# Second attention of a transformer pair: order of TensorE's work and use of three PSUM banks

### What does this kernel compute?

```python
def _L1_xattn_ref(x, latents, ...):            # x: context (64, 77, 128); latents: LN(x) (64, 128, 128)
    heads, dim_head = (16, 64)
    x = layer_norm(x, ln_m_g, ln_m_b)
    lat = layer_norm(latents, ln_l_g, ln_l_b)
    q = lat @ Wq
    kv = jnp.concatenate([x, lat], axis=1) @ Wkv    # 205 rows of keys and values
    k, v = jnp.split(kv, 2, axis=-1)
    ...
    dots = jnp.einsum('bhid,bhjd->bhij', q, k) * scale
    attn = jax.nn.softmax(dots, axis=-1)
    out = jnp.einsum('bhij,bhjd->bhid', attn, v)
    return out.transpose(0, 2, 1, 3).reshape(b, m, heads * dim_head) @ Wout
```

### What was edited?

The turned probabilities get one of banks 0, 1 and 2 by turn instead of bank 2 alone, and keys, values, queries and turned rows share these banks in a fixed plan. TensorE's list in each quarter becomes: scores; two turns behind one another (eight transposes); then keys, values, queries or turned rows, with the output projection in the third quarter; and the weighing last. The turns lag the exponentials by one more slot. ScalarE now copies the turned probabilities of slots 1, 3, 5, 7 (before: 3, 6, 7), VectorE the others. The lists of VectorE and ScalarE follow suit.

```diff
-        GB, VB, PT, NUM, SCORES = bank[0], bank[1], bank[2], bank[3], (bank[4:6], bank[6:8])
+        QUERIES, ROWS, NUM, SCORES = bank[0], bank[1], bank[3], (bank[4:6], bank[6:8])
+        KEYS = (bank[2], bank[1], bank[0], bank[1])
+        VALUES = (bank[2], bank[2], bank[2], bank[1])
+        TURNED = (bank[1], bank[2], bank[0], bank[2])
         Y = NUM[:, 0:P]
-        BY_ACT = (3, 6, 7)
...
             def step(late, n, t, p):
                 q = 1 - p
                 for d in range(4):
-                    if d == 1 and n is not None:
-                        low_queries(n, 1)
+                    if d == 2 and t is not None:
+                        scale_rows(t, q)
+                    if n is not None:
+                        keep_max(n, d)
+                    if d == 0 and late is not None:
+                        keep_probs(late, 6)
+                    if d and n is not None:
+                        keep_probs(n, 2 * d - 2)
+                    if d == 2 and t is not None:
+                        low_rows(t, q)
+                    if n is not None:
+                        invert(n, 2 * d)
                     if d == 3 and t is not None:
                         low_queries(t, 0)
-                    if d == 2 and t is not None:
-                        scale_rows(t, q)
+                        low_keys(t, 0)
+                    if d < 3 and n is not None:
+                        low_keys(n, d + 1)
                     if d == 2 and late is not None:
                         add(late)
                     if n is not None:
-                        keep_max(n, d)
-                    m, s = (late, 6) if d == 0 else (n, 2 * d - 2)
-                    if m is not None and s not in BY_ACT:
-                        keep_probs(m, s)
-                    if d < 3 and n is not None:
-                        low_keys(n, d + 1)
-                    if d == 3 and t is not None:
-                        low_keys(t, 0)
-                    if n is not None:
-                        invert(n, 2 * d)
-                    if m is not None and s + 1 not in BY_ACT:
-                        keep_probs(m, s + 1)
+                        invert(n, 2 * d + 1)
                     if d == 0 and t is not None:
                         normal_rows(t, q)
-                    if d == 2 and t is not None:
-                        low_rows(t, q)
-                    if n is not None:
-                        invert(n, 2 * d + 1)
+                    if d == 0 and n is not None:
+                        low_queries(n, 1)
                     if d == 2 and late is not None:
                         statistics(late)
...
             def step(late, n, t, p):
                 q = 1 - p
                 for d in range(4):
-                    if d == 1 and n is not None:
-                        high_queries(n, 1)
+                    if d == 2 and late is not None:
+                        keep_outputs(late, 1)
+                    if d == 2 and t is not None:
+                        high_rows(t, q)
+                    if d < 2 and late is not None:
+                        keep_probs(late, 5 + 2 * d)
+                    if d >= 2 and n is not None:
+                        keep_probs(n, 2 * d - 3)
+                    if n is not None:
+                        exponential(n, 2 * d)
                     if d == 3 and t is not None:
                         high_queries(t, 0)
-                    if d == 0 and late is not None:
-                        keep_values(late, 3)
-                    if d and n is not None:
-                        keep_values(n, d - 1)
-                    m, s = (late, 6) if d == 0 else (n, 2 * d - 2)
-                    if m is not None and s in BY_ACT:
-                        keep_probs(m, s)
-                    if d == 2 and t is not None:
-                        high_rows(t, q)
+                        high_keys(t, 0)
                     if d < 3 and n is not None:
                         high_keys(n, d + 1)
-                    if d == 3 and t is not None:
-                        high_keys(t, 0)
-                    if n is not None:
-                        exponential(n, 2 * d)
-                    if d == 1 and late is not None:
-                        keep_outputs(late, 1)
-                    if d == 3 and n is not None:
-                        keep_outputs(n, 0)
+                    if d == 0 and late is not None:
+                        keep_outputs(late, 0)
                     if n is not None:
                         exponential(n, 2 * d + 1)
-                    if m is not None and s + 1 in BY_ACT:
-                        keep_probs(m, s + 1)
+                        keep_values(n, d)
+                    if d == 0 and n is not None:
+                        high_queries(n, 1)
...
             def turn_probs(m, s):
 
                 pe.wait_ge(scaled, 8 * m + s + 1)
-                if s:
-                    kept(pe, m, s - 1)
-                else:
-                    kept(pe, m - 1, 7)
                 for k, (at, rows) in enumerate(BLOCKS):
                     for i in range(2):
-                        mm = pe.transpose(PT[0:rows, (2 * k + i) * P:(2 * k + i + 1) * P], probs[:, s % 4, i, at:at + rows], T["ident"][:, :])
+                        mm = pe.transpose(TURNED[s % 4][0:rows, (2 * k + i) * P:(2 * k + i + 1) * P], probs[:, s % 4, i, at:at + rows], T["ident"][:, :])
...
-                wait(pe, v_kept, 4 * n + j)
+                if j < 2:
+                    kept(pe, n - 1, 5 + 2 * j)
+                else:
+                    kept(pe, n, 1 if j == 2 else 4)
...
             def queries(n, c, p):
                 if c == 0:
                     pe.wait_ge(kv_ready, 2 * n + 2)
-                wait(pe, k_lo_ready, 4 * n + 2 * c)
+                    kept(pe, n - 1, 2)
+                else:
+                    kept(pe, n - 1, 6)
                 for i in range(4):
-                    mm = pe.matmul(GB[:, i * P:(i + 1) * P], T["wq"][:, 4 * c + i, :], kv[:, p, 0:P], start=True, stop=True)
+                    mm = pe.matmul(QUERIES[:, i * P:(i + 1) * P], T["wq"][:, 4 * c + i, :], kv[:, p, 0:P], start=True, stop=True)
                 mm.then_inc(q_done, 1)
 
             def keys(n, d, p):
                 if d == 0:
                     pe.wait_ge(kv_lo_ready, n + 1)
-                if d % 2:
-                    pe.wait_ge(k_lo_ready, 4 * n + d)
-                else:
-                    pe.wait_ge(q_lo_ready, 2 * n + d // 2 + 1)
+                    kept(pe, n - 1, 3)
+                elif d == 1:
+                    wait(pe, v_kept, 4 * n)
+                elif d == 2:
+                    pe.wait_ge(q_lo_ready, 2 * n + 2)
...
             def turn_rows(t):
                 pe.wait_ge(xn_ready, t + 1)
                 pe.wait_ge(cn_ready, t + 1)
-                wait(pe, k_lo_ready, 4 * t - 1)
-                pe.transpose(GB[:, 0:P], xn[:, :], T["ident"][:, :])
-                pe.transpose(GB[:, P:J], cn[:, :], T["ident"][0:S, 0:S]).then_inc(turned, 1)
+                kept(pe, t - 1, 0)
+                pe.transpose(ROWS[:, 0:P], xn[:, :], T["ident"][:, :])
+                pe.transpose(ROWS[:, P:J], cn[:, :], T["ident"][0:S, 0:S]).then_inc(turned, 1)
...
                 for d in range(4):
                     if n is not None:
                         scores(n, d)
-                    m, s = (late, 6) if d == 0 else (n, 2 * d - 2)
-                    if m is not None:
-                        turn_probs(m, s)
+                    if d == 1 and late is not None and n is not None:
+                        pe.wait_ge(v_kept, 4 * n + 1)
+                    if d >= 2 and n is not None:
+                        pe.wait_ge(v_kept, 4 * n + d)
+                    if d < 2 and late is not None:
+                        turn_probs(late, 5 + 2 * d)
+                    if d >= 2 and n is not None:
+                        turn_probs(n, 2 * d - 3)
+                    if d == 0 and late is not None:
+                        turn_probs(late, 6)
+                    if d and n is not None:
+                        turn_probs(n, 2 * d - 2)
+                    if d == 3 and t is not None:
+                        queries(t, 0, q)
+                        keys(t, 0, q)
                     if d == 2 and t is not None:
                         pe.wait_ge(kv_ready, 2 * t + 2)
                     if d < 3 and n is not None:
                         keys(n, d + 1, p)
-                    if d == 3 and t is not None:
-                        keys(t, 0, q)
-                    if d < 2 and late is not None:
-                        weigh(late, 4 + 2 * d)
-                    if d >= 2 and n is not None:
-                        weigh(n, 2 * d - 4)
-                    if m is not None:
-                        turn_probs(m, s + 1)
+                    if d == 2 and late is not None:
+                        project(late)
                     if n is not None:
```

(46 more changed lines are left out.)

### Where does the old version spend its time?

How to read it: one execution, slowest core, us unless ns; L and a number is a source line. 1 busy time by engine, 2 the same in 40 slices (tenths; PEclk the granted TensorE clock), 3 DMA queues, 4 the chain that set the end, 5 groups by cost and what they waited for, 6 DMA issues and landing times. The chain is left out here.

```text
span 2475.3 us, 65706 instructions
## 1 busy us (share of the span) xinstructions
PE 2243.7 (91%) x20389; PEld 1845.0 (75%) x20389; DVE 1800.5 (73%) x4383; ACT 1495.4 (60%) x4365; POOL 795.0 (32%) x877
## 2 busy tenths in 40 slices
PE   2999998899979999999999999999999999798807
PEld 1666666788858888888888888888888888575407
DVE  6888886688856676776766766766767667487896
ACT  2777775332326666666666666666666666546955
POOL 2888882000003333333333333333333333340000
PEclk9999997799989999999999999999999999899958
DMA  3221110000000000000000000000000000000004
GB/s 106 77 68 46 43 43 2 1 1 0 0 3 6 5 5 5 5 4 5 5 5 5 4 5 4 5 5 4 5 4 5 5 4 4 4 0 1 0 0 136
DMA packets 77637, 39.35 MB, mean 16 GB/s; under 512 B 15969, under 2 KB 75234, under 8 KB 77586
## 3 DMA queue, kind: packets, MB, share of 16 engines
q1 hardware_dynamic: 77296, 38.66, 5.6%
q10 hardware_dynamic: 290, 0.07, 0.0%
HBM read 30.31 MB, written 8.39 MB: 16 GB/s over the span
## 5 line engine op out<-in xcount | busy, mean ns | idle before, releaser
L1281 POOL TENSOR_TENSOR a_probs<-a_probs,a_rden 128x410 f32<-128x410 f32 x512 | 448.8, 881 | 969.8 <-DVE a_rden L1304 969.8
L1407 ACT ACTIVATE a_probs<-bank,a_negmax 128x205 f32<-128x205 f32 x1024 | 435.2, 443 | 1.2 <-DVE a_negmax L1298 1.2
L1509 PE MATMUL bank<-ident,a_probs 128*128 128x128 f32 (+1 forms) x2048 | 336.3, 287 | 1.2 <-DVE a_turned_probs L1310 1.0
L1440 ACT CAST a_k_hi<-bank 128x412 fp32r<-128x412 f32 x256 | 128.6, 502 | 330.3 <-PE bank L50 326.1
L1298 DVE TENSOR_REDUCE a_negmax<-bank 128x2 f32<-128x410 f32 x512 | 274.3, 577 | 48.3 <-PE bank L1496 48.3
L1525 PE MATMUL bank<-a_turned_probs,a_v 128*64 128x128 f32 (+1 forms) x4096 | 281.6, 278 | 0.9 <-ACT a_turned_probs L1415 0.8
L1509 PEld LDWEIGHTS bank<-ident,a_probs 128*128 128x128 f32 (+1 forms) x2048 | 218.7, 144 | 72.6 <-issue 44.9
L1525 PEld LDWEIGHTS bank<-a_turned_probs,a_v 128*64 128x64 f32 (+1 forms) x4096 | 219.9, 136 | 28.0 <-ACT a_turned_probs L1415 1.0
L1310 DVE COPY a_turned_probs<-bank 128x512 f32<-128x512 f32 x320 | 219.2, 685 | 4.2 <-PE bank L1509 0.2
L1407 ACT ACTIVATION_READ_ACCUMULATOR a_probs<-bank,a_negmax 128x1 f32 x1024 | 220.2, 215 | 0.0
L1345 DVE TENSOR_TENSOR a_k_lo<-bank,a_k_hi 128x412 fp32r<-128x412 f32 x256 | 150.3, 587 | 73.4 <-ACT a_k_hi L1440 55.5
(11 more groups left out here) (308 smaller groups left out, 5712.3 us busy)
## 6 DMA issues: line engine op xcount, KB each, us to landing
a_ctx<-in_ctx SPq DMA_DIRECT2D x128, 38.5 KB
a_ctx_by_row<-in_ctx SPq DMA_DIRECT2D x128, 38.5 KB
x_parked<-x SPq DMA_DIRECT2D x64, 64.0 KB, 1.6
x<-x_parked SPq DMA_DIRECT2D x16, 256.0 KB, 2.9
out_x<-x SPq DMA_DIRECT2D x16, 256.0 KB, 2.4
a_mask<-in_mask SPq DMA_DIRECT2D x16, 154.0 KB, 2.5
a_ctx_by_row<-in_ctx SPq DMA_DIRECT2D x64, 26.0 KB
a_ctx_by_row<-in_ctx SPq DMA_DIRECT2D x64, 25.5 KB
```

Of the source, the lines that this page charges most:

```text
L1281: nc.gpsimd.tensor_tensor(probs[:, s % 4, :, :], probs[:, s % 4, :, :], rden[:, 2 * s:2 * s + 2].unsqueeze(2).to_broadcast([P, 2, J]), ALU ...
L1407: x = nc.scalar.activation(probs[:, s % 4, e, :], two(SCORES[s // 2 % 2][e])[:, s % 2, 0:J], ACT.Exp, bias=negmax[:, s, e:e + 1], accum_ou ...
L1509: mm = pe.transpose(PT[0:rows, (2 * k + i) * P:(2 * k + i + 1) * P], probs[:, s % 4, i, at:at + rows], T["ident"][:, :])
```

### What were the times without the change?

| | before |
|---|---|
| time, median of 3 runs | 2477.37 us |
| time of the profiled execution | 2477.14 us |
| span of the profiled execution | 2475.3 us |
| granted TensorE clock, mean of the span | 0.962 |
| TensorE matmul busy, whole span | 2243.7 us (91%) |
| VectorE busy | 1800.5 us (73%) |
| ScalarE busy | 1495.4 us (60%) |
| GpSimd busy | 795.0 us (32%) |
| from 1400 to 1600 us, in the second attention: TensorE, VectorE, ScalarE, GpSimd busy | 198.83, 139.59, 132.19, 64.06 us of 200 |

### What happened to the run time?

New time over old: 0.9822, so faster.

| | before | after |
|---|---|---|
| median | 2476.72 us (4 runs) | 2432.37 us (4 runs, 2431.41 to 2433.11) |
| span of the profiled execution | 2475.3 us | 2431.3 us |
| granted TensorE clock, mean | 0.962 | 0.960 |
| one unit of the second attention | 22.04 us | 21.35 us |

The ratio is 0.9822, with a 95% interval of 0.9807 to 0.9836: faster by 44 us. A unit is one of the 64 batch entries; its length is the mean distance from one output projection to the next over 1400 to 1900 us in each trace. The 0.69 us a unit times 64 units are 44 us, so that all of the gain lies in this stage.

A forecast was written before the change was run, and what follows sets the result against it. The prediction took TensorE to bound the second attention. Of 0.76 us a unit gained from the removed wait and fewer split groups it kept 0.64 us; 64 units give 41 us, hence 2436 us, range 2410 to 2476 us.

The forecast's parts named there:

- The removed wait: Second attention: keys into bank 0 no longer wait for the low queries to leave it, 0.56 us a unit.
- TensorE sets the pace: Second attention: TensorE sets the pace, while VectorE and ScalarE have room; a unit takes 22.0 us.
- The order: TensorE's list: 9 groups of split products a unit instead of 11, at 0.09 us for leaving one, saves 0.2 us.
- Entering a split group: TensorE's changes from plain to split fp32 work: more than 0.2 us a unit saved if entering costs as well; no size given.
- the second quarter's loop: Shortest quarter: maxima, exponentials, high and low keys take about 4.4 us, no slack; 0.64 of 0.76 us a unit kept.
- The way to a slower kernel: VectorE's list becomes the loop in two quarters, 0.5 us each: 0.24 us a unit lost, 2493 us; chance of slower 0.14.

### Why was the prediction right, and the term in it that was not?

The main cause, stated outright: the new order makes TensorE change the shape of its tile 12 times a unit instead of 16, and each change costs 0.10 to 0.18 us between the starts of its matmuls. That is worth 0.62 us a unit of the second attention, 40 us over 64 units. The removed wait of the keys (0.50 us a unit) was nearly cancelled by new waits (0.45 us). The unit went from 22.04 to 21.35 us, and 64 units make the 44 us.

1. **TensorE sets the pace.** This was right: it is busy 198.27 of 200 us after as well, and every microsecond won or lost lies between the starts of its matmuls.

2. **The removed wait.** The prediction counted 0.56 us a unit for keys that waited, in their bank, for the low queries to leave it. The waits were there (0.58 us a unit between turns and keys), and 0.08 us of them is left: in the second quarter the keys still go into the bank of the queries and start as soon as VectorE has finished the low part. So 0.50 us went. With nothing but this wait removed from the kernel before, by putting two of the four groups of keys in another bank, the kernel took 2449.61 us, 26 us less than before.

3. **The order: the step that was mis-sized.** The prediction took 0.2 us a unit for having 9 groups of split products instead of 11, at 0.09 us for leaving one. It was 0.62 us, and split against plain is not what costs. The 0.20 us that the prediction read behind the last key product was the distance to the weighing; to the values it is 0.11 us, and to the output projection, which is plain fp32 but works on the full array, 0.10 us. The table shows what each passage costs in the traces of the kernel before and the changed one, at a granted clock of 1.00. It takes the distance from the last matmul of one group to the second of the next and subtracts one usual distance of each group (0.11 us; values 0.23 us). In scores and weighing two matmuls that start within 0.01 us count as one. Medians over 1400 to 1900 us:

| from, to | extra us |
|---|---|
| keys to output projection; values to queries; turns to queries (full array to full array, split or plain) | 0.00 to 0.01 |
| turns or queries to keys; turns or projection to values (plain to split, full array) | -0.01 to 0.00 |
| keys, queries or values to weighing | 0.14 |
| turned rows to weighing | 0.10 |
| queries, values or projection to scores | 0.17 to 0.18 |
| scores to turns; weighing to turns | 0.15 |
| weighing to scores | 0.18 |

The passages that cost are those in which the tile in the records changes: `64*128` for scores, `128*64` for weighing, and `128*128` for the others. A side of 77 instead of 128, as half of the values have it, costs nothing extra. Leaving a small tile costs as entering it does, and going from one small tile to the other costs too. The old order had four such changes in a quarter (to scores, to turns, to weighing, to turns); the new one has three (to scores, to turns, to weighing). Summed over a unit they are 2.46 us before and 1.84 us after. Runs bear the size out. Two kernels have the new banks and none of the waits of the second quarter. The one with the weighing last, and two jobs of VectorE and ScalarE moved ahead, took 2407.28 us. The one with the weighing put back between keys and values, which makes four changes a quarter again, took 2446.27 us. Those 39 us are 0.6 us a unit, and the faster kernel still has a wait of 0.15 us a unit behind the queries. Entering a split group, which the prediction named and didn't count, costs nothing on balance: the second key product comes 0.18 instead of 0.11 us after the first, but the first starts 0.03 instead of 0.11 us after the last matmul before it. The Trainium skill, TensorEngine Tiling (Array Packing), section Key Properties, has "Mode switching requires drain" for a change of tiling mode; the 0.10 to 0.18 us in each direction agree with it, while no run here shows that it is a drain. More semaphore waits as the reason are excluded: with sixteen satisfied ones more a unit the changed kernel took 2433.24 us instead of 2432.37 us.

4. **What was given back.** The prediction walked the second quarter's loop (maxima, exponentials, high keys, low keys), found no slack, and kept 0.12 us a unit off for it. The place was right, and so were the low queries ahead of the maxima; it did not name the normalised rows of `x` and context, which stood ahead of both on VectorE. The size was 0.45 us: the maxima began 1.64 us after their scores, the turned rows waited 0.22 to 0.25 us and the next scores 0.20 us. With the 0.08 us left of the keys' wait the quarter took 4.98 us instead of the 4.4 us of the prediction's sum. With the normalised rows moved ahead on VectorE alone the kernel took 2422.74 us; with ScalarE's high queries moved ahead as well, 2407.28 us. There the quarter takes 4.44 us. These two moves are worth 25 us, although they bring the wait of 0.15 us a unit behind the queries.

So the total of 41 us forecast against 44 us measured is close by luck. It rests on two errors of opposite sign, 27 us too little for the order and 21 us too little taken off for new waits, with the removed wait some 4 us smaller than counted. The way to a slower kernel that the prediction named (0.5 us in each of two quarters) is what happened in one quarter, at about its size.

What stays open: that it is the tile shape, and no other property of scores and weighing, that makes the passages dear wasn't isolated by a run of its own. It is read from the distances, where every passage to or from a tile of 64 rows or columns costs and no other does. With the old order and only the banks of the keys changed, the keys started 0.54 us a unit earlier behind the turns, which would be 34 us; the kernel gained 26 us, as the values behind the turns came 0.13 us a unit later. Why they did stays open too.

### What carries over to other kernels?

On an engine that is busy all the time, read the distance between the starts of successive groups and compare the same group with different successors; that gives the price of an order, which busy time hides. Count the changes of tile shape in the list, and order it so that there are fewer: here the two kinds with small tiles went next to one another, which left three changes of four, and full-array kinds next to one another cost nothing, split or plain. When such an order shortens a stretch of TensorE's list, walk the loop of the other engines through that stretch first: here two jobs that nobody waited for yet, the rows on VectorE and a copy of values on ScalarE, stood ahead of one that the loop needed, and moving them gave 25 us.

### What did the runs show of the hardware?

- A change between full-array matmuls and those with 64 rows or 64 columns, in either direction, and also from 64 columns to 64 rows, cost 0.10 to 0.18 us each at a granted clock of 1.00. The weighing took 1.03 us until the next start whether turns, values or scores came behind it.
- A change between plain fp32 and split (fp32r) matmuls on the full array cost nothing: -0.01 to 0.01 us.
- Satisfied semaphore waits on TensorE cost nothing that shows: 512 more instructions in the profile, 0.9 us, within the spread of the runs.
- Eight transposes take 0.85 us until keys start and 0.93 us until queries or the projection start. The second key product then follows after 0.18 us instead of 0.11 us, so that nothing is won by it.
